# Biases of q, k and v taken out of TensorE's products, and the experts' output product in rounded parts

### Which function is being tuned?

```python
# self-attention, H = 16 heads of D = 32, here over groups of four tokens
q = x @ Wq.T + bq;  k = x @ Wk.T + bk;  v = x @ Wv.T + bv
att = softmax(rope(q) @ rope(k) / sqrt(D))
x = layernorm(x + (att @ v) @ Wo.T + bo)
# mLSTM over a context: q from x, k and v from ctx
h = ((qk / sqrt(D)) * exp(log_D - max_log_D)) / normalizer @ v
x = layernorm(x + rmsnorm_heads(h) * ln_scale)
# 8 experts, the best one for each token
gate = sigmoid(slope * (score - center)); best = argmax(gate); s = max(gate)
x = layernorm(x + (1 - s) * x + s * (bias_w[best] + degen[best] @ (update[best] @ (x - debias[best]))))
```

### What was edited?

The q and k products now accumulate on a bias that ScalarE has copied into the bank beforehand (`p_seed_q`, `p_seed_k`); both use bank 4, one after the other. The bias of v is added by GpSimd to `v_sb` before it is stored. The biases arrive as three broadcast loads of 128x512. The experts' output product becomes three fp32r products; its left operand's high part is ScalarE's copy, its low part a VectorE subtraction (`x_LTlow`). The transpose of L moves to the next step, behind the score products; `x_F` moves to bank 6. On GpSimd `r_r2` moves one place forward and `p_xres` waits for KT. WARM goes from 68 to 112.

```diff
-WARM = 68
+WARM = 112
...
             def store_v(t):
-                sp.wait_ge(s.v_sb, upto(t))
+                sp.wait_ge(s.vb_sb, upto(t))
...
             for n in (0, 2, 1):
                 load_weight(n)
+                sp.dma_start(bias_bc[n][:], bqkv[:, n * E:(n + 1) * E].broadcast_to([P, E])).then_inc(s.b_in[n], 16)
...
             def p_q(t):
...
                 pe.wait_ge(s.xlow_sb, upto(t))
-                edge(pe, t, (s.xhigh_sb, 0), (s.QT_sb, 1), (s.fn1_sb, 5))
-                bias(4, 0)
+                pe.wait_ge(s.seedq_sb, upto(t))
+                edge(pe, t, (s.xhigh_sb, 0))
                 product(4, x_high, x_low, 0, False).then_inc(s.q_ps, 1)
...
             def p_k(t):
...
-                pe.wait_ge(s.x2T_sb, upto(t, 4))
-                edge(pe, t, (s.xhigh_sb, 0), (s.xlow_sb, 0), (s.Hs_sb, 3), (s.y3_sb, 6), (s.LT_sb, 6))
-                bias(6, 1)
-                product(6, x_high, x_low, 1, False).then_inc(s.k_ps, 1)
+                pe.wait_ge(s.seedk_sb, upto(t))
+                edge(pe, t, (s.xhigh_sb, 0), (s.xlow_sb, 0))
+                product(4, x_high, x_low, 1, False).then_inc(s.k_ps, 1)
...
-                bias(7, 2)
-                product(7, x_high, x_low, 2, False).then_inc(s.v_ps, 1)
+                product(7, x_high, x_low, 2, True).then_inc(s.v_ps, 1)
...
             def x_Y(t):
-                pe.wait_ge(s.LT_sb, upto(t))
-                edge(pe, t, (s.x2T_sb, -1), (s.KT_sb, -5))
-                mm(bank[6][:], LT[:], degen_sb[:], start=True, stop=True).then_inc(s.Y_ps, 1)
+                if begins(t, 0):
+                    pe.wait_ge(s.dl_set, 1)
+                pe.wait_ge(s.LTlow_sb, upto(t))
+                edge(pe, t, (s.LT_sb, 0), (s.x2T_sb, -1))
+                mm(bank[6][:], LT[:], degen_high[:], start=True, stop=False)
+                mm(bank[6][:], LT[:], degen_low[:], start=False, stop=False)
+                mm(bank[6][:], LT_low[:], degen_high[:], start=False, stop=True).then_inc(s.Y_ps, 1)
...
                 if b.real():
                     a_S(b)
+                if g.real():
+                    x_LT(g)
...
                 if e.real():
                     x_F(e)
-                if f.real():
-                    x_LT(f)
...
+            def p_seed_q(t):
...
+                act.wait_ge(s.KT_sb, upto(t, 1))
+                go(bank[4][:], bias_bc[0][:], ACT.Copy, scale=float(D) ** -0.5).then_inc(s.seedq_sb, 1)
+
+            def p_seed_k(t):
...
+                act.wait_ge(s.QT_sb, upto(t))
+                go(bank[4][:], bias_bc[1][:], ACT.Copy).then_inc(s.seedk_sb, 1)
...
             def p_xres(t):
+                pool.wait_ge(s.KT_sb, upto(t))
                 pool.wait_ge(s.r_in[t.parity()], landed(t, 1))
...
+            def p_vb(t):
...
+                pool.wait_ge(s.v_sb, upto(t))
+                pool.wait_ge(s.acol_sb, upto(t, 2))
+                tt(v_sb[:], v_sb[:], bias_bc[2][:], ALU.add).then_inc(s.vb_sb, 1)
...
+            def x_LTlow(t):
+                dve.wait_ge(s.LT_sb, upto(t))
+                edge(dve, t, (s.Y_ps, 1))
+                tt(LT_low[:], bank[6][0:NL, 0:P], LT[:], ALU.subtract).then_inc(s.LTlow_sb, 1)
```

More of the change, by code:

```diff
@@ L115, in bass_decoder @@
         w_low = [sb(f"w{n}_low", [P, CH, E], F32R) for n in "qkvo"]
-        bias3 = sb("bias3", [P, 3 * E], BF16)
-        bias_mid = sb("bias_mid", [1, 3 * E], BF16)
+        bias_bc = [sb(f"bias_{n}", [P, E]) for n in "qkv"]
         ones_bf = sb("ones_bf", [P, P], BF16)
@@ L133, in bass_decoder @@
         degen_sb = sb("degen_sb", [NL, E])
+        degen_high = sb("degen_high", [NL, E], F32R)
+        degen_low = sb("degen_low", [NL, E], F32R)
         xrow_sb = sb("xrow_sb", [P, 3, NX])
@@ L215, in bass_decoder @@
         L = sb("L", [P, NL])
-        LT = sb("LT", [NL, P])
+        LT = sb("LT", [NL, P], F32R)
+        LT_low = sb("LT_low", [NL, P], F32R)
         y3 = [sb(f"y3_{i}", [P, E]) for i in range(2)]
@@ L227, in bass_decoder @@
         bank = {i: stack.enter_context(nc.psum_tensor(f"bank{i}", [P, 512], F32)) for i in range(4, 8)}
-        once = """first_in const_in lowo_set bias_step prod_set shift_ps scale_set
+        once = """first_in const_in lowo_set warm_ps prod_set shift_ps dh_set dl_set scale_set
             shift_set pads_set high_set low_set center_set mean_set""".split()
-        each = """xT_ps xhigh_sb xlow_sb q_ps k_ps v_ps QT_sb KT_sb v_sb xres_sb
+        each = """xT_ps xhigh_sb xlow_sb q_ps k_ps v_ps seedq_sb seedk_sb QT_sb KT_sb v_sb vb_sb xres_sb
             S_ps max_sb sub_sb ex_sb sum_sb rec_sb exn_sb PT_sb
@@ L238, in bass_decoder @@
             x2T_ps x2T_sb F_ps fz_sb fz2_sb fn1_sb fn2_sb fn3_sb fs_sb fu_sb fv_sb fe_sb fe1_sb
-            gate_sb gmax_sb gkey_sb gkmax_sb oh_sb L_sb LT_ps LT_sb Y_ps y3_sb st3_sb mv3_sb
+            gate_sb gmax_sb gkey_sb gkmax_sb oh_sb L_sb LT_ps LT_sb LTlow_sb Y_ps y3_sb st3_sb mv3_sb
             ve3_sb ln3_sb rs3_sb nm3_sb yo_sb""".split()
-        four = "Dx_sb Dm_sb C_sb w_in".split()
+        four = "Dx_sb Dm_sb C_sb w_in b_in".split()
         two = "x_in c_in r_in mb_in v_in".split()
@@ L251, in bass_decoder @@
                 [Mb[1][:, 4 * c:4 * c + 4, :].rearrange("p g n -> p (g n)") for c in range(CH)]]
-        bias_in = [t[0:1, :] for t in (y3[0], y3[1], yo)]
-        bias_rest = [t[0:1, :] for t in (x1[0], x1[1], x2[0])]
-        firsts = [(id_sb[:], ident), *[(bias_in[n], bqkv[:, n * E:(n + 1) * E]) for n in range(3)]]
         consts = [
@@ L262, in bass_decoder @@
         ]
-        FIRST_IN = 16 * len(firsts)
         CONST_IN = 16 * len(consts)
@@ L336, in _ @@
             load_x(Tile(0))
-            for dst, src in firsts:
-                sp.dma_start(dst, src).then_inc(s.first_in, 16)
+            sp.dma_start(id_sb[:], ident).then_inc(s.first_in, 16)
             for n in (0, 2, 1):
                 load_weight(n)
+                sp.dma_start(bias_bc[n][:], bqkv[:, n * E:(n + 1) * E].broadcast_to([P, E])).then_inc(s.b_in[n], 16)
             load_x(Tile(1))
@@ L379, in transposes @@
                 return last
-            def bias(b, n):
-                mm(bank[b][:], ones_bf[:], bias3[:, n * E:(n + 1) * E], start=True, stop=False)
             def product(b, high, low, n, first):
                 for c in range(CH):
-                    mm(bank[b][:], high[:, c, :], w_high[n][:, c, :], start=first and c == 0, stop=False)
-                    mm(bank[b][:], high[:, c, :], w_low[n][:, c, :], start=False, stop=False)
+                    mm(bank[b][:], high[:, c, :], w_high[n][:, c, :], start=first and c == 0, stop=False, skip_group_check=True)
+                    mm(bank[b][:], high[:, c, :], w_low[n][:, c, :], start=False, stop=False, skip_group_check=True)
                 for c in range(CH):
-                    last = mm(bank[b][:], low[:, c, :], w_high[n][:, c, :], start=False, stop=c == CH - 1)
+                    last = mm(bank[b][:], low[:, c, :], w_high[n][:, c, :], start=False, stop=c == CH - 1,
+                              skip_group_check=True)
                 return last
@@ L401, in p_q @@
                     pe.wait_ge(s.low_set, 1)
-                    pe.wait_ge(s.bias_step, 5)
                 pe.wait_ge(s.xlow_sb, upto(t))
-                edge(pe, t, (s.xhigh_sb, 0), (s.QT_sb, 1), (s.fn1_sb, 5))
-                bias(4, 0)
+                pe.wait_ge(s.seedq_sb, upto(t))
+                edge(pe, t, (s.xhigh_sb, 0))
                 product(4, x_high, x_low, 0, False).then_inc(s.q_ps, 1)
@@ L410, in p_k @@
                     pe.wait_ge(s.low_set, 3)
-                    pe.wait_ge(s.bias_step, 15)
-                if begins(t, 3):
-                    pe.wait_ge(s.shift_set, 1)
-                pe.wait_ge(s.x2T_sb, upto(t, 4))
-                edge(pe, t, (s.xhigh_sb, 0), (s.xlow_sb, 0), (s.Hs_sb, 3), (s.y3_sb, 6), (s.LT_sb, 6))
-                bias(6, 1)
-                product(6, x_high, x_low, 1, False).then_inc(s.k_ps, 1)
+                pe.wait_ge(s.seedk_sb, upto(t))
+                edge(pe, t, (s.xhigh_sb, 0), (s.xlow_sb, 0))
+                product(4, x_high, x_low, 1, False).then_inc(s.k_ps, 1)
             def p_v(t):
@@ L421, in p_v @@
                     pe.wait_ge(s.low_set, 2)
-                    pe.wait_ge(s.bias_step, 10)
                 pe.wait_ge(s.acol_sb, upto(t, 2))
                 edge(pe, t, (s.xhigh_sb, 0), (s.xlow_sb, 0))
-                bias(7, 2)
-                product(7, x_high, x_low, 2, False).then_inc(s.v_ps, 1)
+                product(7, x_high, x_low, 2, True).then_inc(s.v_ps, 1)
             def a_S(t):
@@ L532, in x_F @@
                 pe.wait_ge(s.x2T_sb, upto(t))
-                pe.wait_ge(s.QT_sb, upto(t, -4))
-                edge(pe, t, (s.KT_sb, -4))
                 for c in range(CH):
-                    last = mm(bank[4][:, 0:NW], x2T[:, c, :], wx_sb[:, c, :], start=(c == 0), stop=(c == CH - 1))
```

(67 more changed lines are left out.)

### Where does the old version spend its time?

The page is one execution under the profiler, slowest core; times in us unless marked ns, Lnnn a source line. Parts: engine busy times, 40 slices in busy tenths (PEclk is TensorE's granted clock), DMA queues, the critical chain, the costliest instruction groups (busy, mean ns, idle before and its releaser), DMA issues.

```text
span 1593.7 us, 67946 instructions
## 1 busy us (share of the span) xinstructions
PE 1518.9 (95%) x27404; PEld 1199.6 (75%) x27404; DVE 1323.9 (83%) x3273; ACT 946.1 (59%) x2897; POOL 697.1 (44%) x1039
## 2 busy tenths in 40 slices
PE   6889999999999999999999999999999999999974
PEld 4667777777777777777777777777777778777752
DVE  6466888788888888888888888888888888888865
ACT  3354656556656665665666566566656656665652
POOL 2133435445534544543454454445445534544541
PEclk8999999999999999999999999999999999999965
DMA  6233333333333433433343333334333333433310
GB/s 205 82 98 86 115 115 108 103 110 119 115 110 106 132 102 107 122 113 111 106 130 103 106 123 113 112 106 132 103 113 114 118 108 105 132 103 118 90 62 33
DMA packets 195143, 174.71 MB, mean 110 GB/s; under 512 B 141887, under 2 KB 143551, under 8 KB 186890
## 3 DMA queue, kind: packets, MB, share of 16 engines
q1 hardware_dynamic: 195082, 173.87, 36.1%
HBM read 139.76 MB, written 34.08 MB: 109 GB/s over the span
## 4 chain that ended last, share of the span: by engine, by line
PE 92%; DVE 3%; issue 3%; ACT 1%; DMA 1%; SPq 0%; POOL 0%; DVEq 0%; POOLq 0%; ACTq 0%
PE bank L386 15%; PE bank L387 15%; PE bank L389 15%; PE bank L378 8%; PE quad L440 5%; PE quad L454 5%; PE bank L513 4%; PE bank L548 4%; PE quad L501 4%; PE bank L483 4%; PE bank L536 4%; PE quad L523 4%; PE bank L382 4%; PE quad L434 1%; PE bank L494 1%
## 5 line engine op out<-in xcount | busy, mean ns | idle before, releaser
L820 POOL TENSOR_TENSOR ex<-ex,w_rec 128x512 f32<-128x512 f32 x64 | 67.2, 1050 | 585.2 <-DVE w_rec L964 585.2
L679 ACT ACTIVATE Dx<-Mb,a_col 128x128 f32<-128x128 f32 x1024 | 319.5, 391 | 2.6 <-DMA Mb<-m_rows 2.4
L825 POOL TENSOR_SCALAR_AFFINE_SELECT Dx<-Dx 128x512 f32<-128x512 f32 x256 | 157.2, 637 | 71.2 <-ACT Dx L679 71.2
L1024 DVE SCALAR_TENSOR_TENSOR Dx<-quad,Dx 128x512 f32<-128x512 f32 x256 | 158.1, 677 | 5.4 <-POOL Dx L825 3.1
L721 ACT ACTIVATE ln<-ve 128x1 f32<-128x1 f32 x192 | 38.3, 199 | 202.8 <-DVE ve L985 202.8
L649 ACT ACTIVATE x1T<-bank 128x512 f32<-128x512 f32 x64 | 38.3, 599 | 151.2 <-PE bank L378 151.2
L386 PE MATMUL bank<-wv_high,x_high 128*128 128x512 f32 x256 | 115.4, 451 | 1.8 <-issue 1.8
L386 PE MATMUL bank<-wq_high,x_high 128*128 128x512 f32 x256 | 115.8, 452 | 0.0
L454 PEld LDWEIGHTS quad<-PT,VG 32*32 32x32 f32 x8192 | 74.9, 103 | 52.0 <-issue 51.3
L386 PE MATMUL bank<-wk_high,x_high 128*128 128x512 f32 x256 | 113.9, 445 | 0.0
L386 PE MATMUL bank<-wo_high,O_high 128*128 128x512 f32 x256 | 106.1, 414 | 0.0
(11 more groups left out here) (164 smaller groups left out, 4350.8 us busy)
## 6 DMA issues: line engine op xcount, KB each, us to landing
Mb<-m_rows SPq DMA_DIRECT2D x64, 1024.0 KB, 4.7
xb<-in_x SPq DMA_DIRECT2D x256, 64.0 KB
cb<-in_ctx SPq DMA_DIRECT2D x64, 256.0 KB, 2.7
xr<-in_x SPq DMA_DIRECT2D x64, 256.0 KB, 2.9
v_rows<-v_sb SPq DMA_DIRECT2D x64, 256.0 KB, 2.7
VG<-v_rows SPq DMA_DIRECT2D x64, 256.0 KB, 3.9
out_dram<-yo SPq DMA_DIRECT2D x64, 256.0 KB, 2.8
Dx<-in_wq SPq DMA_DIRECT2D x4, 256.0 KB, 3.6
```

Of the source, the lines that this page charges most:

```text
L679: last = go(Dx[t.parity()][:, j, n, :], Mb[t.parity()][:, h, :], ACT.Exp, bias=a_col[t.parity()][:, h:h + 1], scale=-1.0)
L825: nc.gpsimd.affine_select(Dx[t.parity()][:, j], Dx[t.parity()][:, j], compare_op=ALU.is_ge, fill=0.0, base=0, pattern=[[0, CH], [1, P]], c ...
L1024: stt(out=Dx[t.parity()][:, j], in0=quad[:, j, :].rearrange("p (c n) -> p c n", n=P), scalar=float(D) ** -0.5, in1=Dx[t.parity()][:, j], o ...
```

### What were the times without the change?

| what | value |
|---|---|
| median of the runs | 1593.91 us |
| profiled execution, its own time | 1595.41 us |
| its span | 1593.7 us |
| TensorE (PE) busy | 1518.9 us, 95% |
| VectorE (DVE) busy | 1323.9 us, 83% |
| ScalarE (ACT) busy | 946.1 us, 59% |
| GpSimd (POOL) busy | 697.1 us, 44% |
| chain that ended last, share of PE | 92% |
| mean granted clock of TensorE | 0.969 |
| bias matmuls, L382 | 192, 75.5 us |
| experts' output product, L548 | 128, 77.1 us |
| a copy of 128x512 by ACT (x1T, L649) | 64, 599 ns each |
| an add of 128x512 by POOL (xr and bo, L816) | 64, 1364 ns each |
| x1 by DVE, L1001 | 64, 1032 ns each |

### What did the forecast say?

TensorE was taken to bound the kernel at 23.0 us a tile; with VectorE's waits limiting the gain, 0.85 us for each of 64 tiles, 54 us, and about nothing for the beginning gave 1594 - 54 = 1540 us, range 1520 to 1566.

### Faster or slower?

New time over old: 0.9969, so close to no change.

The changed kernel takes 1585.97 us, the median of 16 runs (1581.78 to 1596.33), beside 1591.49 us for the kernel before on the same chips. The ratio is 0.9969, with a 95% interval from 0.9957 to 0.9981: faster by 0.3%, some 5 us, where 54 us were forecast. The profiled execution has a span of 1588.4 us.

What follows compares the result with a forecast made beforehand.

Steps and rivals of the forecast that it cites:

- TensorE bounds the kernel before, at 23.0 us a tile, so what leaves it leaves the time: Steady part: TensorE busy 198.80 of 200 us, period 23.0 us; work removed there shortens the time until another engine binds.
- Three bias matmuls are 0.69 us and the experts' product saves 0.36 us, 1.05 us a tile: TensorE, each tile: bias matmuls at 0.23 us each go, experts' product falls from 1.05 to 0.69 us; 1.05 us less together.
- VectorE keeps the period near 22.1 to 22.2 us, and wins some tenths back: VectorE's waits between scores, weights and projection can't all close, keeping 22.1 to 22.2 us; some tenths return at KT and x1.
- The 0.3 us for the low part of LT: VectorE, each tile: the new low part of LT adds about 0.3 us to 20.1 us of busy time.
- The relief that was hoped for from making the add of xr and bo wait for KT: GpSimd's residual add waits for KT, so VectorE's KT turn (1.06 us) and x1 (1032 ns) should win some tenths back.
- From 23.0 us down by what leaves TensorE: TensorE's steady period: 23.0 us less 1.05 us a tile, to 21.95 us.
- ScalarE's seeds and GpSimd's add of the bias of v don't bind: Each tile: seeds add 1.2 us to ScalarE's 14.2, the add 1.4 us to GpSimd's 10.6; both have gaps.
- the road to "slower" by a ring of turn, seed and product: Bank 4, q and k: seeds waiting on VectorE delay products over 1.05 us a tile, ending near 1610 us; slower 0.03.
- About nothing for the beginning: Kernel's beginning: bias splits go and three broadcast loads come, for a net change of about nothing.

### Why was the prediction wrong?

**The main cause.** TensorE was freed of work, but of less than forecast, and VectorE's ordered list, with its short waits, became the bound. The evidence is the kernel after with a further 3.8 us in 200 of TensorE's busy time taken away, by narrowing four matmuls a tile to 64 of 512 columns: 1584.85 us against 1585.97, no gain worth the name, with VectorE busy for 180 of 200 us in both. What grew most in that list is a small operation of 128x8 (L, line 1113) which GpSimd's residual add, moved one place forward, now holds: 1102 ns on average instead of 346. With that add alone back at its old place the kernel took 1577.46 us, L took 0.29 us again, and VectorE waited for TensorE again. That is 8.5 of the 46 us between 1540 and 1586. The rest is what TensorE's list did not give up, as follows.

**TensorE bounds the kernel before, at 23.0 us a tile, so what leaves it leaves the time.** The first half held in part. The 23.0 us were one short step. From the scores of one tile to those of the next, 22 of the 51 steps from the twelfth tile on (the steady part) took 23.5 us, and in each of these VectorE's x1, beside GpSimd's add of xr and bo, lasted 1.60 us or more; TensorE waited for x1 25 times in the run. The mean was 23.22 us. With the three bias matmuls narrowed and no new work for anyone the kernel before took 1580.71 instead of 1592.16 us, and its short steps 22.8 us. The second half did not hold, since the next bound lay so near.

**Three bias matmuls are 0.69 us and the experts' product saves 0.36 us, 1.05 us a tile.** This term was mis-sized. By start times in the two traces q lost 0.13 us, v 0.14, k 0.23 and the experts' product 0.14: 0.64 us a tile. What was priced was the distance between two equal products. The first product of q, of v and of the experts' group stands 0.33 to 0.34 us ahead of the next, where equal ones stand 0.23 us apart; in q and v the bias matmul had covered that lead. Only k, which follows products of its own kind, gave back the whole 0.23 us.

**VectorE keeps the period near 22.1 to 22.2 us, and wins some tenths back.** The first part is the step that failed most: the mean of the same 51 steps after is 23.03 us. The 0.3 us for the low part of LT was about right (229 ns on average), but only work that the diff adds to VectorE was counted, not what GpSimd's moved and added operations do to the work that is there: L takes 0.76 us more on average. In sum VectorE's busy time rose by 5.5 us in 200, 0.63 us a tile, and TensorE waited. The relief that was hoped for from making the add of xr and bo wait for KT did come for x1: 869 ns on average instead of 1032, and no long steps any more. Their excess of half a microsecond in 22 of 51 steps is 0.23 us a step, as much as the whole gain of the steady part (23.22 to 23.03 us). For KT's turn it did not come, 1.05 us after as before (1.06); that turn is simply longer than QT's, which takes 0.71.

**From 23.0 us down by what leaves TensorE: the three stretches of a step.** Between scores and weights, weights and k, k and the next scores, TensorE's stretches were 8.07, 7.45 and 7.47 us in a short step before. With the add of the residual at its old place they were 8.00, 7.56 and 7.16: from scores at 807.10 over weights at 815.10 and k at 822.66 to scores at 829.82. In the first, the transpose of L, newly put there, eats 0.1 to 0.2 of the 0.27 us that q and the experts' product save. In the second, v's 0.14 us are lost to a wait for ScalarE's a_col and eFM (0.19 us). The seed of k stands ahead of these two in ScalarE's list, but it isn't the reason: with both seeds cut to 8 of 512 columns as well, the wait stayed (20.2 us over the run against 20.7), and ScalarE then sat idle in front of them for GpSimd's f_v, for which the operation f_e ahead of them waits (59 times in the run, 29.7 us in all, against 2 times with the seeds whole). Only the third stretch gained, 0.31 us. So even without the hold 0.27 of the 0.64 us reached the short step, and the mean step, without the long ones, went from 23.22 to 22.78 us; in time, 16.6 us beside the 1594.07 us of the kernel before run with it, of 54 forecast. Narrowing two matmuls of v in that kernel took it from 1577.46 to 1556.29 us, so the middle stretch is one where TensorE's time counts.

**ScalarE's seeds and GpSimd's add of the bias of v don't bind.** For the seeds this was right: with both cut to 8 of 512 columns the kernel after took 1584.04 us, 1.9 us less. So the road to "slower" by a ring of turn, seed and product was not taken. The add of v's bias was not tried by itself.

**About nothing for the beginning.** Slightly wrong: the eleventh tile's scores come at 281.7 us instead of 277.5. The trace has ScalarE's first seed waiting for a broadcast bias until 12.80 us, ahead of the copy of x that ran at 8.35 us before. TensorE's granted clock was also lower there, 0.95 from 100 to 300 us where it was 0.98 before. How the 4.2 us divide between these wasn't tried, nor what the longer warm-up does. Over the whole run the mean granted clock was 0.964 to 0.972 in the kernel after and 0.970 to 0.979 in the runs of the kernel before beside the experiments; what that is worth stays open.

### What carries over to other kernels?

When work leaves the engine that binds, write down the period as stretches between the hand-overs and, for each, what the second engine needs there; the gain of a stretch ends where that engine's list begins to bind, and work moved from a slack stretch into a tight one is a cost. Read the period over many steps and not from one, as steps can differ: here every second one could be half a microsecond longer. On the second engine count also the operations that GpSimd will hold, by laying both timelines side by side at the new order: a move of one place made one operation 0.8 us longer in each tile here, and cost 8.5 us of the time. And make experiments that thin an engine's work by narrowing instructions, not by removing them, where the code runs in a loop.

### What did the runs show of the hardware that had not been expected?

A VectorE operation of 128x8 can last until a GpSimd add of 128x512 beside it ends: L ended at 831.34 us, the add at 831.31, and L was 1.15 us long instead of 0.29. The other small operations g_key (829.05 to 829.95, beside an add that ended at 829.94) and h_ve (825.21 to 826.12, beside one that ended at 826.09) do the same, and did before. A large one can too: x1 of 128x512 took 1.63 us at 810.51 in the kernel before, beside an add from 810.58 to 811.86, and 0.55 us at 833.97. The Trainium skill, in "GPSIMD Engine Reference", section "Specifications", says that GpSimd's SBUF interfaces are shared with VectorE and contend with VectorE instructions in a two-port mode or with two SBUF inputs. The trace agrees for h_ve and g_key, which read two SBUF tiles. For L and x1, which read one tile and two columns of scalars, it shows the hold and not which of the two conditions made it. The operation r, which reads one of its two inputs from PSUM, took 0.68 us at 831.55 beside an add of 1.30 us and was not held.

Four matmuls fewer in a TensorE step of the loop made the kernel 221 us slower (1807.42 us), with 276 packets on the instruction queue instead of 42 and gaps of 1 to 3.5 us that end with "issue". The same matmuls narrowed instead took 1584.85 us. The Trainium skill, in "Runtime: NRT & Kernel Launch", section "Instruction fetch mechanics", says that a taken branch to code outside the pages that are held forces a fetch and a stall. The packets and the gaps agree with that, but that the gaps are such stalls is not shown, nor why a shorter body should fall outside and the longer one not.
